# Self attention's projections ordered ahead of its scores, and two weight chunks split at other places

**Trace summary.** How to read it: one execution, slowest core, us unless ns; L and a number is a source line. 1 busy time by engine, 2 the same in 40 slices (tenths; PEclk the granted TensorE clock), 3 DMA queues, 4 the chain that set the end, 5 groups by cost and what they waited for, 6 DMA issues and landing times.

```text
span 254.7 us, 7198 instructions
## 1 busy us (share of the span) xinstructions
PE 218.4 (86%) x2889; PEld 182.9 (72%) x2889; DVE 163.7 (64%) x344; ACT 131.4 (52%) x299; POOL 128.3 (50%) x98
## 2 busy tenths in 40 slices
PE   1799999999999975765993689999999999994973
PEld 1657768778788864652582588899999999883861
DVE  2975646768677643486587979886965566443233
ACT  2416756877766535643583276478865334431120
POOL 2897199997988696023000927785899100000000
PEclk9999999999999999995795559999999999998599
DMA  6829704245145051300005050475700000000002
GB/s 217 231 27 383 264 4 119 69 148 167 24 146 165 3 160 29 145 4 1 3 0 167 0 167 18 150 229 170 242 27 4 0 3 3 3 0 8 3 0 89
DMA packets 18168, 22.85 MB, mean 90 GB/s; under 512 B 3450, under 2 KB 15826, under 8 KB 18130
## 3 DMA queue, kind: packets, MB, share of 16 engines
q1 hardware_dynamic: 18130, 22.33, 27.7%
HBM read 21.79 MB, written 0.52 MB: 88 GB/s over the span
## 4 chain that ended last, share of the span: by engine, by line
PE 68%; DVE 15%; ACT 5%; POOL 4%; issue 4%; DMA 2%; DVEq 0%; ACTq 0%; POOLq 0%
PE ps L917 15%; PE ps L934 12%; PE ps L704 5%; PE ps L687 5%; PE ps L781 4%; PE ps L669 4%; PE ps L658 4%; PE ps L634 4%; PE ps L882 3%; PE ps L960 3%; PE ps L627 2%; DVE we L1543 2%; POOL wp L496 2%; DMA xs<-in_x_dram 2%; PE ps L575 1%
## 5 line engine op out<-in xcount | busy, mean ns | idle before, releaser
L496 POOL TENSOR_TENSOR wp<-stage,wp 128x2048 f16<-128x2048 f32 x13 | 54.9, 4225 | 0.8
L917 PE MATMUL ps<-xg,wp 128*128 128x128 f16 x576 | 42.0, 230 | 4.3 <-issue 3.8
L1186 ACT ACTIVATE ps<-ps,biasT 128x128 f32<-128x128 f32 x96 | 26.7, 341 | 31.0 <-PE ps L917 31.0
L917 PEld LDWEIGHTS ps<-xg,wp 128*128 128x128 f16 (+1 forms) x576 | 37.9, 103 | 6.2 <-issue 4.3
L490 POOL TENSOR_SCALAR stage<-stage 128x2048 f32<-128x2048 f32 x14 | 27.7, 1982 | 25.5 <-ACT wp L1039 20.1
L934 PE MATMUL ps<-wp,hp 128*128 128x256 f16 (+1 forms) x288 | 37.1, 277 | 1.8 <-DVE yp L1532 1.6
L1521 DVE CAST hp<-ps 128x512 f16<-128x512 f32 x24 | 16.5, 689 | 27.6 <-ACT ps L1186 27.5
L934 PEld LDWEIGHTS ps<-wp,hp 128*128 128x128 f16 x288 | 27.1, 99 | 5.4 <-issue 2.4
L1053 ACT ACTIVATE prob<-ps,nmax 128x256 f32<-128x256 f32 x64 | 25.1, 477 | 6.7 <-DVE nmax L1309 6.4
L1309 DVE TENSOR_REDUCE nmax<-ps 128x4 f32<-128x1024 f32 x16 | 19.5, 1222 | 11.3 <-PE ps L634 11.2
L1039 ACT ACTIVATE wp<-stage 128x2048 f16<-128x2048 f32 x10 | 19.1, 1916 | 0.0
(11 more groups left out here) (192 smaller groups left out, 416.2 us busy)
## 6 DMA issues: line engine op xcount, KB each, us to landing
stage<-in_L_ffn_w_dram SPq DMA_DIRECT2D x16, 1024.0 KB, 5.5
ctx_ring<-in_ctx_dram SPq DMA_DIRECT2D x4, 512.0 KB, 5.3
stage<-in_L_ffn_rw_dram SPq DMA_DIRECT2D x1, 1024.0 KB, 7.0
xs<-in_x_dram SPq DMA_DIRECT2D x1, 512.0 KB, 3.9
out_dram<-xn SPq DMA_DIRECT2D x4, 128.0 KB, 1.8
wraw<-in_L_xattn_q_w_dram SPq DMA_DIRECT2D x1, 256.0 KB, 4.2
wraw<-in_L_xattn_k_w_dram SPq DMA_DIRECT2D x1, 256.0 KB, 4.4
wraw<-in_L_xattn_v_w_dram SPq DMA_DIRECT2D x1, 256.0 KB, 4.6
```

The costliest lines, as they stand in the source:

```text
L496: pool.tensor_tensor(lo, stage[:, k % STAGE, :], hi, ALU.subtract).then_inc(split_lo_p, 1)
L917: m = pe.matmul(ps[:, 2 + half, i * P:(i + 1) * P], weights(expert(b), wl, dc * HID + hc * P, P), xg[:, b % 2, xl, dc, :], start=(n == 0), ...
L1186: m = act.activation(piece, piece, ACT.Silu, bias=bias, scale=1 / WSCALE)
```

**Timings so far.**

- time, median of 3 runs: 258.91 us (256.19 to 258.94)
- profiled execution: its time, its span: 256.86 us, 254.7 us
- TensorE matmul busy in the span: 218.4 us (86%)
- VectorE busy: 163.7 us (64%)
- ScalarE busy: 131.4 us (52%)
- GpSimd busy: 128.3 us (50%)
- granted TensorE clock, 134.0 to 147.5 us: 0.53
- granted TensorE clock, 148.0 to 151.0 us: 0.50
- granted TensorE clock, 155 to 188 us: 1.00
- TensorE busy, 91 to 98 us: 4.07 of 7.00 us

**Reference program.**

```python
def layer(x, ctx):                       # x (8, 64, 256), ctx (8, 256, 256)
    x = x + cross_attention(norm(x), ctx, mask)      # 16 heads of 16
    # self attention: 8 heads of 32, low-rank q, k, v per head
    xh = norm(x).reshape(b, s, 8, 32)
    lowrank = lambda U, V, b: einsum('bshr,hdr->bshd', einsum('bshd,hrd->bshr', xh, V), U) + b
    q, k, v = lowrank(Uq, Vq, bq), lowrank(Uk, Vk, bk), lowrank(Uv, Vv, bv)
    x = x + softmax(q k / sqrt(32)) v
    y = norm(x)
    logits = silu(y @ rw1 + rb1) @ rw2 + rb2         # (512, 1024) -> (512, 8)
    k_prob, k_index = softmax(top_k(logits, 2))
    for e in range(8):
        we = sum(where(k_index == e, k_prob, 0))
        x = x + we * (silu(y @ w1[e] + b1[e]) @ w2[e] + b2[e])
    return x
```

**Patch.** Three things are ordered differently; no operation is added or left out.

- Self attention: the first tile's transposition and projections run on TensorE within the last two cross units, and each later tile's projections are issued before the scores of the tile ahead. ScalarE and VectorE follow in their orders; the waits of the transpositions are adapted. GpSimd applies the last tile's norm scale ahead of the whole split of chunk 6.
- Chunk 7: ScalarE makes its high part after the last router silus, VectorE its low part after the overflow table and the first block's turned one-hots. Before, both stood ahead of the last router halves.
- Chunk 8: GpSimd splits it after chunk 7's low part is done. Before, it did so before the overflow table was ready, and waited for the table afterwards. ScalarE's high parts from chunk 10 on take other places between the experts' steps.

```diff
--- before.py
+++ after.py
@@ -529,19 +529,16 @@
             norm_scale(1, 2)
             add_value_bias(2)
             low(5)
-            high(6)
-            scale(6)
             norm_scale(1, 3)
             add_value_bias(3)
-            low(6)
+            split(6)
             for t in range(NT):
                 norm_scale(2, t)
                 pool.wait_ge(xn_ready, xn_count(2, t))
                 pool.wait_ge(x3p_hi, t + 1)
                 pool.tensor_tensor(x3p[:, 1, t, :], xn[:, t, :], x3p[:, 0, t, :], ALU.subtract).then_inc(x3p_lo, 1)
-            split(8)
-            pool.wait_ge(owner_ready, 1)
-            for k in range(9, NCHUNK):
+            wait_low_part(pool, 7)
+            for k in range(8, NCHUNK):
                 if k in LOW_BY_POOL:
                     split(k)
 
@@ -713,11 +710,15 @@
                 return m
 
             def turn_x1(t):
+
                 pe.wait_ge(xn_ready, xn_count(1, t))
-                pe.wait_ge(exp_ready, 2 * UNITS)
-                pe.wait_ge(pt_out_a, UNITS)
-                pe.wait_ge(pt_out_d, UNITS)
-                pe.wait_ge(x1_ready, NT if t == 3 else t + 1)
+                if t < 2:
+                    pe.wait_ge(exp_ready, 2 * (UNITS - 1 + t))
+                elif t == 2:
+                    pe.wait_ge(pt_out_a, UNITS)
+                    pe.wait_ge(pt_out_d, UNITS)
+                else:
+                    pe.wait_ge(x1_ready, NT)
                 turn_tile(t).then_inc(x2t_done, 1)
 
             def project(t):
@@ -790,6 +791,11 @@
                 turn_probs(u)
                 if u == 0:
                     compose_uv()
+                if u == UNITS - 2:
+                    turn_x1(0)
+                if u == UNITS - 1:
+                    project(0)
+                    turn_x1(1)
                 if u:
                     times_values(u - 1)
             times_values(UNITS - 1)
@@ -804,21 +810,23 @@
                     pe.wait_ge(r1_act, hc - 2)
                 router_products(ps[:, hc % 3, early], hc, early).then_inc(r1_done, 1)
 
-            for i in range(NT):
-                turn_x1(i)
-                if i >= 1:
-                    self_scores(i - 1)
-                project(i)
-                if i >= 2:
-                    self_turn(i - 2)
-                if i >= 3:
-                    self_values(i - 3)
+            project(1)
+            self_scores(0)
+            turn_x1(2)
+            project(2)
+            self_scores(1)
+            self_turn(0)
+            turn_x1(3)
+            self_scores(2)
+            project(3)
+            self_values(0)
+            self_turn(1)
             self_scores(3)
+            self_values(1)
             self_turn(2)
-            self_values(1)
             turn_x2(0)
+            self_values(2)
             self_turn(3)
-            self_values(2)
             turn_x2(1)
             self_values(3)
             turn_x2(2)
@@ -1128,17 +1136,24 @@
             for u in range(UNITS):
                 if u + 1 < UNITS:
                     exps(u + 1)
+                if u == UNITS - 2:
+                    x1_turned(0)
                 probs_turned(u)
 
-            for i in range(NT):
-                x1_turned(i)
-                if i >= 1:
-                    self_exp(i - 1)
-                queries_keys_values(i)
-                if i >= 2:
-                    self_probs(i - 2)
+            x1_turned(1)
+            queries_keys_values(0)
+            x1_turned(2)
+            queries_keys_values(1)
+            self_exp(0)
+            queries_keys_values(2)
+            self_probs(0)
+            x1_turned(3)
+            self_exp(1)
+            queries_keys_values(3)
+            self_exp(2)
+            self_probs(1)
+            self_probs(2)
             self_exp(3)
-            self_probs(2)
             x2_turned(0)
             self_probs(3)
             x2_turned(1)
@@ -1156,7 +1171,6 @@
             x2_turned(3)
             for hc in range(4, HC):
                 router_silu(hc)
-            split(7)
             for half in range(2):
                 act.wait_ge(r1_done, HC + half + 1)
                 for i in range(4):
@@ -1164,6 +1178,7 @@
                     m = act.activation(h32[:, half, i * P:(i + 1) * P], ps[:, (3, 5)[half], i * P:(i + 1) * P],
                                        ACT.Silu, bias=biasT[:, RB + hc:RB + hc + 1], scale=1 / WSCALE)
                 m.then_inc(r1_act, 1)
+            split(7)
             act.wait_ge(gap_ready, 1)
             act.activation(th[:, :], gap[:, :], ACT.Tanh, scale=0.5).then_inc(th_ready, 1)
             split(8)
@@ -1197,7 +1212,6 @@
             gathered(0)
             gathered(1)
             split(9)
-            split(10)
             hidden(0)
             act.wait_ge(owner_ready, 1)
             extras = act.value_load(owner[0:1, EXTRA:], min_val=0, max_val=EXTRA)
@@ -1206,18 +1220,20 @@
                     gathered(b + 2)
                 hidden(b + 1)
                 if b == 0:
+                    split(10)
+                if b == 2:
+                    split(13)
+                if b == 4:
+                    split(16)
+                output(b)
+                if b == 0:
                     split(11)
                 if b == 1:
                     split(12)
                 if b == 2:
-                    split(13)
+                    split(14)
                 if b == 3:
                     split(15)
-                if b == 4:
-                    split(16)
-                output(b)
-                if b == 2:
-                    split(14)
 
             def chain(b):
                 if b + 2 < NBLK:
@@ -1399,7 +1415,13 @@
                 if u == 2:
                     rw2_pair()
             add_cross(3)
+            self_centre(0)
             norm_apply(1, 3)
+            self_centre(1)
+            self_centre(2)
+            add_self(0)
+            self_centre(3)
+            norm_apply(2, 0)
 
             def router_pair(hc):
                 dve.wait_ge(r1_act, hc + 1)
@@ -1408,12 +1430,6 @@
                 dve.tensor_tensor(rh[:, 1, hc, 0:TAIL * P], r32[:, hc % 2, :], rh[:, 0, hc, 0:TAIL * P],
                                   ALU.subtract).then_inc(r1_lo, 1)
 
-            for i in range(NT):
-                self_centre(i)
-                if i == 2:
-                    add_self(0)
-                if i == 3:
-                    norm_apply(2, 0)
             add_self(1)
             x2_low(0)
             norm_apply(2, 1)
```

**Effect.** Change in run time: -3.5%.

The kernel after takes 249.16 us in the median (247.30 to 249.78, 4 runs) against 258.2 us (256.19 to 258.94, 4 runs): a ratio of 0.965, 95% interval 0.957 to 0.973. Where a kernel was timed several times, its median is over all its runs and its ratio over those within 1.5% of its fastest.

The account below looks back on a forecast made before the run. Where the change acts no engine is saturated; chains of short TensorE, ScalarE and VectorE steps set the time. 3.3 + 1.9 + 1.3 + 1.0 = 7.5 us off 258.9; it took 251.0 us, range 247.0 to 254.5.

Parts of the forecast that it names:

- Self attention, 3.3 us: Self attention: projections no longer wait for ScalarE between scores, so the third tile's router operand is ready 3.3 us earlier.
- the cross units end about 2.7 us later: End of cross attention on TensorE: two transpositions (0.44 us each) and a projection (1.16 + 0.61 us) precede the last value products.
- the late scale on GpSimd: Self attention: the tile-3 scale waited behind chunk 6, so VectorE stood 2.64 us and began the first centring at 95.03 us.
- Router end, 1.9 us: Between last silus and logits: without chunk 7's steps on ScalarE and VectorE the second half's pair ends some 1.9 us earlier.
- Experts' weights, 1.3 us: Experts' weights: the 4.07 us multiply coincides with GpSimd's chunk 8 subtraction; TensorE waited only 1.29 us, so 1.3 us counted.
- Clock, 1.0 us, an estimate: First hidden layer: the clock was 0.50 through it; with less idling before it, an estimated 1 us comes back.
- The slow end that was feared: Experts: chunks 8 and on start some 5 us later on GpSimd; if chunk 11 or 15 is late, about 263 us.

**Why the time fell by 9 us, and where the prediction was off.**

The main cause is the order of the work in self attention on TensorE and ScalarE. From the last maxima that VectorE takes in cross attention to the router's first product on TensorE the kernel before took 35.5 us and the kernel after 30.9 us, 4.6 of the 9.2 us between the two traces. With self attention alone put back the stretch took 35.8 us again, and the kernel 252.5 us (ratio 0.9815 to before, 0.974 to 0.989, against 0.965, 0.957 to 0.973, for the whole change).

Before, TensorE waited 5.4 us in all for ScalarE to turn the tiles' queries, keys and values into operands of their scores. ScalarE did this for the second tile only after the exponential of the first, which in turn waited for the first tile's scores and VectorE (start, us, engine; idle before in brackets; kernel before):

```profile
96.47 0.63 ACT L1116 ACTIVATE prob<-prob 128x512 f32<-128x512 f32 x1 [2.81 <-DVE prob L1364]
97.01 1.12 ACT L1108 ACTIVATE qbd<-ps,biasT 128x128 f32<-128x128 f32 x4
...
98.54 0.69 PE L745 MATMUL ps<-qbd 32*64 32x64 f32 x32 [2.56 <-ACT s_v L1112]
```

With the projections issued a tile ahead, the same conversion stands before the exponential, beside TensorE's other products, and the second tile's scores start without a wait (kernel after):

```profile
95.14 1.15 ACT L1116 ACTIVATE qbd<-ps,biasT 128x128 f32<-128x128 f32 x4
...
96.40 0.68 ACT L1124 ACTIVATE prob<-prob 128x512 f32<-128x512 f32 x1
...
96.83 0.69 PE L746 MATMUL ps<-qbd 32*64 32x64 f32 x32
```

In all, the scores waited 0.2 us for ScalarE there. No run changes TensorE's order without ScalarE's, so the two are shown only together. The 4.6 us are made up as follows, each part read from one execution:

- The projections ahead of the scores, together with GpSimd's new order: 3.3 us. With these, and nothing moved into the cross units, the stretch took 32.2 us.
- The first tile's steps inside the last two cross units: 1.4 us more. Without them TensorE waits 0.46 us twice for ScalarE's copies there.
- GpSimd's new order around chunk 6 (the last tile's scale first, then the whole chunk) costs 0.75 us of this: with the old one kept, the stretch took 30.1 us. GpSimd then does the chunk's first two steps while it would otherwise stand 3.64 us for the last cross tile; with the new order the next norm's scale, whose variance VectorE had at 103.89 us, waits for the chunk until 105.04 us. On the kernel before the same step alone had gained 0.7 us, as there the last tile's scale waited behind the chunk's first two steps.

The rest: chunk 7 out of the router's end gave 1.8 us (put back alone, the wait for the last group of logits products went from 0.64 to 2.45 us). Chunk 8 behind the overflow table gave 1.5 us (alone on the kernel before: from the first gather to the first hidden layer 4.80 instead of 6.28 us). Some 1.8 us lie in two stretches where the clock rose earlier, the router's first layer (12.35 instead of 13.55 us) and the first hidden layer up to the second (6.77 instead of 7.39 us). The profiled execution gave 0.5 us back before anything that the change touches. Times alone share the gain out less sharply: with self attention put back the median lies 5.7 us below that of before and 3.3 us above that of the kernel after, and each ratio is uncertain by some 2 us.

The forecast of 251.0 us (range 247.0 to 254.5 us) was right in direction and within 2 us. Its sum of 7.5 us gives 251.4 us from 258.9 us. In part the fit of the sum to the 9.2 us between the traces is luck: 1.2 of the 1.7 us that it lacks come from a scatter of the clock that it did not count. Its terms one by one:

- *Self attention, 3.3 us.* The forecast said that ScalarE would no longer hold TensorE between the tiles' scores, that the cross units would end 2.7 us later, and that the first value products would come 3.2 us earlier (102.3 instead of 105.45 us). The mechanism held, the size was too small: 4.6 us. The step that was off first is "the cross units end about 2.7 us later". Their last value products started 1.8 us later, counted from the last maxima. The forecast added full row lengths, 0.44, 1.16, 0.61 and 0.44 us; but the rows of TensorE overlap. In the chain of waits of the kernel after the same work takes (start, us, what):

```profile
88.77 0.89 PE ps L729 x8
89.67 0.45 PE ps L733 x4
90.11 0.22 PE ps L709 x2
```

  1.56 us, and with the other transposition (0.22 us) 1.78 us. In all, the first value products came 5.2 us earlier, counted from the last maxima; this step is 0.9 of the 2.1 us that the forecast lacked. The other 1.2 us lie in the tiles behind it. Their projections too are shorter in the chain than their rows (1.54 us instead of 1.77 us for the second tile), but no run takes these 1.2 us apart. Of the gain 0.6 us was lost again up to the router: from the first value products to the router's first product it took 14.0 us, against 13.4 us before and 13.3 us with GpSimd's old order kept. The forecast had named the late scale on GpSimd as what held VectorE for 2.64 us, and did not weigh what the scale ahead of the whole chunk would cost the next norm.
- *Router end, 1.9 us.* The forecast said that without chunk 7's 1.90 us on ScalarE and 2.29 us on VectorE the last pair of hidden values (their high and low parts, which VectorE makes) ends 1.9 us earlier. Measured 1.8 us. What counted was when that pair could end, not the sum of the two removed lengths.
- *Experts' weights, 1.3 us.* The forecast took TensorE's wait of 1.29 us, and not the multiply of 4.07 us on VectorE, as what the collision with chunk 8 costs. Measured 1.5 us, so that was right: 3.9 us went away on VectorE, but TensorE still has its gathers and turns to do. That chunk 7 would fit on VectorE ahead of the second block's turning held too, with 1.12 us to spare.
- *Clock, 1.0 us, an estimate.* It was claimed for the first hidden layer alone, with less idle time before it as the reason. That stretch became 0.6 us shorter; the forecast had nothing for the router's first layer, where 1.2 us came. These 1.2 us don't show as an effect of the change: over eight profiled executions the stretch took 12.02 to 13.55 us, with self attention in the old order at 12.02, 12.06, 12.12 and 13.55 us and in the new one at 12.15, 12.35, 12.88 and 13.37 us. For the first hidden layer it is open. Its 48 products took 4.91 and 4.21 us in the two executions with TensorE's wait in place and 3.17 to 4.28 us in the six without it; the ranges overlap.
- *The slow end that was feared*, about 263 us with weight chunks too late on GpSimd, didn't occur. GpSimd began chunk 8 only 2.0 us later than before (142.56 instead of 140.55 us), where some 5 us were feared. It had the last expert's first chunk done at 183.4 us, and the hidden layer that needs it began at 191.2 us; TensorE shows no wait for a chunk:

```profile
PE ps L925 <- issue: 3.7, 2, 2.7
PE ps L859 <- DVE picked L1472: 2.0, 1, 2.0
PE ps L942 <- DVE yp L1547: 1.6, 1, 1.6
PE ps L890 <- DVE onehot L1490: 1.2, 1, 1.2
```

  These are the largest waits of TensorE from 124 us on in the kernel after (waiter, releaser, us in total, times, longest). The first stands at 224 and 227 us, among the overflow blocks; the kernel before has the same one with 3.8 us.

What stays open: how much of the clock's part belongs to the change, and what a kernel with the new order on TensorE and the old one on GpSimd takes over several runs (its one run, 246.11 us, lies below the runs of the kernel after, 247.30 to 249.78 us, but a single run decides nothing).

**What to carry to other kernels.**

Where scores wait for an operand that another engine converts, issue the next tile's projections first, let the converting engine take them ahead of the current tile's exponential, and put the first tile's into the end of the phase before. Price a moved step on TensorE by its length in the chain of waits, not by the length of its row, and price a stalled VectorE operation by what the waiting TensorE would have done anyway. An order that helps on an in-order helper engine (here a small scale ahead of a 1 MB chunk) must be looked at again once the producer's time shifts: it gained 0.7 us in one kernel and cost 0.75 us in the other, one execution each.

**What the runs showed of the hardware.**

In the kernel before a multiply of 128x32 on VectorE took 4.07 us, from 142.57 to 146.64 us. GpSimd's subtraction of 128x2048 had begun just before it and ended at 146.59 us:

```profile
142.53 4.06 POOL L496 TENSOR_TENSOR wp<-stage,wp 128x2048 f16<-128x2048 f32 x1
```

With GpSimd idle the multiply took 0.19 us, in the kernel after and with chunk 8 alone moved. The Trainium skill, page "SBUF — State Buffer", section "Who interferes with whom", says that a VectorE instruction with two SBUF inputs and a GpSimd instruction that reads SBUF contend for a shared port pair, and that the later one blocks fully. The trace agrees: both inputs of the multiply lie in SBUF, and it ended when GpSimd did. The same section says that an instruction with at most one SBUF input, outside the two-port modes, doesn't contend; the norm statistics of 128x256 agree, with 0.43 us at 103.06 us in the kernel after, inside the subtraction that ran from 101.00 to 105.08 us, and the same 0.43 us at 107.78 us in the kernel before, with GpSimd idle.

TensorE's granted clock fell from 1.00 (2.4 GHz) to 0.50 (1.2 GHz) in every profiled execution during self attention's last tiles and again after the logits, and the moment of its return moved between executions of the same work. In the kernel after it was 0.50 from 109 us on and came back near 118 us (windows of the kernel after; stretch, length, busy us of TensorE, its weight loads, VectorE, ScalarE and GpSimd, then granted clock, DMA share, GB/s):

```profile
109.00:118.00 9.00, 6.50 (x47) 3.94 (x48) 5.53 (x19) 3.22 (x6) 2.35 (x4) 0.50 0.05 19
118.00:120.00 2.00, 2.00 (x14) 1.15 (x13) 1.23 (x3) 1.07 (x2) 0.00 (x0) 0.97 0.00 0
```

The router's first product had run at 114.73 us, some 3.4 us before the rise. In the kernel before it ran at 118.84 us, and the clock was still 0.50 up to 124 us, so the rise came more than 5 us behind it:

```profile
124.00:125.00 1.00, 1.00 (x6) 0.53 (x5) 0.44 (x1) 0.20 (x1) 0.00 (x0) 0.66 0.00 0
```

The first 24 products took 5.72 and 6.91 us. The kernel with chunk 8 alone moved has the same instructions as the kernel before up to the logits; its router's first layer took 12.02 us, against 13.55 us. So 1.5 us between two executions can come from this alone, and a gain of that size is read from the stretches, not from one time.
